# Mixer output placed later with second buffers, and column sums taken by the Gram products

## What was changed

In layer 0, `MIXED` lies seven steps behind `SECOND`, or eight where seven would fall on a `TOTAL` step; `rr` and the factor `ff` get two buffers, by the parity of the tile. The last `SECOND` is two steps earlier. The scaled rows of batch norm have a column of ones behind them (257 columns, a ring of seven), so that their Gram product carries the column sums, and the two products with one column go. In layer 1 each half of `z` is kept 129 columns apart with a column of ones; two Gram products of 129 columns replace two of 128, two of one column and one of 256 columns by ones for each tile. The rows of column sums that the product with ones had spread over all partitions are now made once, after the last tile: VectorE widens the sums and TensorE turns them (`mixer1_sums`).

```diff
 FACTORS = -(-T // SCALED)
-SECOND0, SECOND1 = FACTORS + 4, GR - 7
+SECOND0, SECOND1 = FACTORS + 4, GR - 9
 SECOND = [SECOND0 + o * (SECOND1 - SECOND0) // (T - 1) for o in range(T)]
 ...
 LENGTH = [b + 5 for b in SECOND]
-MIXED = [b + 6 for b in SECOND]
+MIXED = [b + 7 + (b + 7 in TOTAL) for b in SECOND]
 assert not set(TOTAL) & set(MIXED)
 ...
 YRING = 8
+HRING = YRING * D // (D + 1)
 assert all(N0[o + YRING] + 1 > PART0[p] + 7 for p, (lo, hi) in enumerate(PARTS) for o in range(lo, min(hi, T - YRING)))
 ...
         wc_, bd_, wres_, w1t_, w2t_, brow_, bres_, dw_, bn_, hh_, ks_, sq_, sqsum, oo_, osq_, rr_, ff_, y_, ust_, junk = areas(
-            KD * TD, KQ * P, 4 * D, KD * D, KD * D, 2 * D, D, KQ, 6 * KQ, 20 * P, 2 * P, 2 * KQ * P, P, 4 * P, 4 * P, 4 * P, 3 * P,
+            KD * TD, KQ * P, 4 * D, KD * D, KD * D, 2 * D, D, KQ, 6 * KQ, 20 * P, 2 * P, 2 * KQ * P, P, 4 * P, 4 * P, 8 * P, 3 * P,
             YRING * D, 2 * D, D, start=GATHER)
 ...
         hh = hh_.rearrange("p (s j n) -> p s j n", s=2, j=10)
-        ks, sq, oo, osq, rr, ff = (v3(a, P) for a in (ks_, sq_, oo_, osq_, rr_, ff_))
+        ks, sq, oo, osq, ff = (v3(a, P) for a in (ks_, sq_, oo_, osq_, ff_))
+        rr = rr_.rearrange("p (s j n) -> p s j n", s=2, j=4)
         bn = v3(bn_, KQ)
 ...
         Y, ust = v3(y_, D), ust_.rearrange("p (s k n) -> p s k n", s=2, k=KD)
-        hb = v3(y_, D)
+        hb = v3(y_[:, 0:HRING * (D + 1)], D + 1)
         gram, zz = v3(hh_[:, 0:KD * D], D), v3(sq_, TD)
 ...
         g1w1_, g1w2_, g1h_, g1b1_, g1row_, kvp_, vwb_, kwc_, z_, csq_, hst_, agg_ = areas(
-            KD * HID1, 8 * D, 2 * 8 * P, 8, D, 4 * D, 2 * D, 8, 3 * D, 2 * D, 3 * 4 * HEADS, 3 * D, start=GATHER)
+            KD * HID1, 8 * D, 2 * 8 * P, 8, D, 4 * D, 2 * D, 8, 3 * KD * (P + 1), 2 * D, 3 * 4 * HEADS, 3 * D, start=GATHER)
         g1w1, g1w2, g1h = v3(g1w1_, HID1), v3(g1w2_, D), g1h_.rearrange("p (s m n) -> p s m n", s=2, m=8)
-        zb, csq = v3(z_, D), v3(csq_, D)
+        zaug, csq = v3(z_, KD * (P + 1)), v3(csq_, D)
+        zs = z_.rearrange("p (s m n) -> p s m n", s=3, m=KD)
+        zb = zs[:, :, :, 0:P]
         hst = hst_.rearrange("p (s a h) -> p s a h", s=3, a=4)
 ...
                 act.wait_ge(S("mix_f"), o + 1)
-                nc.scalar.activation(ff[:, 2, :], ff[:, 0, :], ACT.Sqrt, scale=1e-30).then_inc(S("mix_eps"), 1)
+                nc.scalar.activation(ff[:, 2, :], ff[:, o % 2, :], ACT.Sqrt, scale=1e-30).then_inc(S("mix_eps"), 1)
 ...
                     act.wait_ge(S("sum"), MIXED[o - 1] + 1)
-                nc.scalar.activation(osq_, rr_, ACT.Square).then_inc(S("mix_osq"), 1)
+                nc.scalar.activation(osq, rr[:, o % 2, :, :], ACT.Square).then_inc(S("mix_osq"), 1)
 ...
                     act.wait_ge(S("m1_ss"), t - 1)
-                nc.scalar.activation(csq[:, t % 2, :], zb[:, t % 3, :], ACT.Square).then_inc(S("m1_sq"), 1)
+                nc.scalar.activation(v3(csq[:, t % 2, :], P), zb[:, t % 3, :, :], ACT.Square).then_inc(S("m1_sq"), 1)
 ...
             for m in range(KD):
-                nc.tensor.matmul(PS[:, 2 + m, 0:P], zeros[:, :], ident[:, :], start=True, stop=False, skip_group_check=True)
-                nc.tensor.matmul(PS[:, 2 + m, P:D], zeros[:, :], ident[:, :], start=False, stop=False, skip_group_check=True)
-            nc.tensor.matmul(PS[:, 2, D:D + KD], zeros[:, :], ident[:, 0:KD], start=False, stop=False, skip_group_check=True)
+                for at, n in ((0, P), (P, P), (D, 1)):
+                    nc.tensor.matmul(PS[:, 2 + m, at:at + n], zeros[:, :], ident[:, 0:n], start=at == 0, stop=False,
+                                     skip_group_check=True)
             before_pe(pe, 0)
 ...
                     pe.wait_ge(S("l0_hfree"), t - 1)
-                h = hb[:, t % YRING, :]
+                h = hb[:, t % HRING, :]
                 for k in range(KD):
 ...
                 for m in range(KD):
-                    nc.tensor.matmul(PS[:, 2 + m, 0:D], h[:, m * P:(m + 1) * P], h,
-                                     start=False, stop=False, skip_group_check=True)
-                    ins = nc.tensor.matmul(PS[:, 2, D + m:D + m + 1], h[:, m * P:(m + 1) * P], ones[:, 0:1],
+                    ins = nc.tensor.matmul(PS[:, 2 + m, 0:D + 1], h[:, m * P:(m + 1) * P], h,
                                            start=False, stop=False, skip_group_check=True)
 ...
                 for j in range(4):
-                    nc.tensor.matmul(mixed_rows(bank), rr[:, j, :], wres[:, j, :], start=j == 0, stop=j == 3)
-                nc.tensor.matmul(mixed_scalars(bank)[:, 1:2], ff[:, 0, :], ident[:, 0:1], start=True, stop=True)
+                    nc.tensor.matmul(mixed_rows(bank), rr[:, o % 2, j, :], wres[:, j, :], start=j == 0, stop=j == 3)
+                nc.tensor.matmul(mixed_scalars(bank)[:, 1:2], ff[:, o % 2, :], ident[:, 0:1], start=True, stop=True)
                 pe.wait_ge(S("mix_osq"), o + 1)
 ...
             stage_end(pe, 3)
-            for at in range(0, D, P):
-                nc.tensor.matmul(PS[:, 0, at:at + P], zeros[:, :], ident[:, :], start=at == 0, stop=False, skip_group_check=True)
-                nc.tensor.matmul(PS[:, 1, at:at + P], zeros[:, :], ident[:, :], start=at == 0, stop=False, skip_group_check=True)
-            nc.tensor.matmul(PS[:, 1, D:D + KD], zeros[:, :], ident[:, 0:KD], start=False, stop=False, skip_group_check=True)
+            for at, n in ((0, P), (P, P), (D, KD)):
+                nc.tensor.matmul(PS[:, 0, at:at + n], zeros[:, :], ident[:, 0:n], start=at == 0, stop=False, skip_group_check=True)
 ...
                 pe.wait_ge(S("m1_z"), t + 1)
-                z = zb[:, t % 3, :]
                 for m in range(KD):
-                    nc.tensor.matmul(PS[:, 0, m * P:(m + 1) * P], z[:, m * P:(m + 1) * P], z[:, m * P:(m + 1) * P],
-                                     start=False, stop=False, skip_group_check=True)
-                    nc.tensor.matmul(PS[:, 1, D + m:D + m + 1], z[:, m * P:(m + 1) * P], ones[:, 0:1],
-                                     start=False, stop=False, skip_group_check=True)
-                ins = nc.tensor.matmul(PS[:, 1, 0:D], ones[:, :], z[:, 0:D],
-                                       start=False, stop=False, skip_group_check=True)
+                    ins = nc.tensor.matmul(PS[:, 0, m * (P + 1):(m + 1) * (P + 1)], zb[:, t % 3, m, :],
+                                           zaug[:, t % 3, m * P:m * P + P + 1], start=False, stop=False, skip_group_check=True)
                 if t == T - 1:
-                    for b in range(2):
-                        nc.tensor.matmul(PS[:, b, 0:P], zeros[:, :], ident[:, :], start=False, stop=True,
-                                         skip_group_check=True)
-                    ins = nc.tensor.matmul(PS[:, 1, D:D + KD], zeros[:, :], ident[:, 0:KD], start=False, stop=True,
+                    ins = nc.tensor.matmul(PS[:, 0, 0:P], zeros[:, :], ident[:, :], start=False, stop=True,
                                            skip_group_check=True)
 ...
+            def mixer1_sums():
+                pe.wait_ge(S("m1_col"), 1)
+                for m in range(KD):
+                    ins = nc.tensor.matmul(PS[:, 1, m * P:(m + 1) * P], kt2[:, m, :], ident[:, :], start=True, stop=True)
+                ins.then_inc(S("m1_mm"), 1)
 ...
                     mixer1_pe(g - 3)
+                if g == T + 3:
+                    mixer1_sums()
                 for o in range(T):
 ...
             def scaled_row(t):
-                if t >= YRING:
-                    v.wait_ge(S("l0_g"), t - YRING + 1)
-                nc.vector.tensor_scalar(hb[:, t % YRING, :], X[:, t, :], rf0[:, t:t + 1], nf0[:, t:t + 1],
+                if t >= HRING:
+                    v.wait_ge(S("l0_g"), t - HRING + 1)
+                nc.vector.tensor_scalar(hb[:, t % HRING, 0:D], X[:, t, :], rf0[:, t:t + 1], nf0[:, t:t + 1],
                                         ALU.mult, ALU.add).then_inc(S("l0_hb"), 1)
 ...
                 v.wait_ge(S("gram_sb"), 1)
-                nc.vector.tensor_scalar(sc[:, 7, 0:KD], PS[:, 2, D:D + KD], 1.0 / N, None, ALU.mult).then_inc(S("gram_sb"), 1)
+                nc.vector.tensor_scalar(sc[:, 7, 0:KD], PS[:, 2:2 + KD, D], 1.0 / N, None, ALU.mult).then_inc(S("gram_sb"), 1)
                 v.wait_ge(S("bn_cw"), 1)
 ...
             def mixer_bound(o, bank):
-                nc.vector.tensor_scalar(ff[:, 0, :], bank[:, 3 * P:4 * P], 1.0 / A2, 1.0, ALU.mult, ALU.max)\
+                nc.vector.tensor_scalar(ff[:, o % 2, :], bank[:, 3 * P:4 * P], 1.0 / A2, 1.0, ALU.mult, ALU.max)\
                     .then_inc(S("mix_f"), 1)
 ...
             def mixer_divide(o):
-                at = hh[:, o % 2, :, :]
+                at, r = hh[:, o % 2, :, :], rr[:, o % 2, :, :]
                 v.wait_ge(S("mix_eps"), o + 1)
-                ch(nc.vector.tensor_tensor(rr, at[:, 6:10, :], ff[:, 2:3, :].to_broadcast((P, 4, P)), ALU.add))
```

(29 more changed lines are left out.)

## The program it belongs to

```python
# layer 0, one tile after another; h0 = log map of the normed rows
h = relu(batchnorm(h0 @ w_qkv))            # batch norm needs the mean and the Gram matrix of h0
...
vk = jnp.einsum('ngdl,ngel->ngde', v, k)   # L = 1 here
out = jnp.einsum('ngde,ngdl->ngdl', vk, q)
out = out / (jnp.sum(v, -1, keepdims=True) + ATT_EPS)
...
ft = conv1d(ft, w_res, pad=0) + b_res[None, :, None]
# layer 1; z = rows normalised within each of 8 heads
k, v = z * kw + kb, z * vw + vb
kv = jnp.einsum('bhnd,bhne->bhde', k, v) / N   # from z'z and the column sums of z
out = jnp.einsum('bhnd,bhde->bhne', q, kv)
```

## Baseline

| | |
|---|---|
| median of three runs | 1916.45 us (1908.52 to 1917.47) |
| profiled execution, its own time | 1920.97 us |
| span of its profile | 1919.2 us |
| TensorE matmul busy | 1559.3 us (81%) |
| VectorE busy | 975.5 us (51%) |
| GpSimd busy | 996.1 us (52%) |
| ScalarE busy | 634.8 us (33%) |
| mean granted TensorE clock | 0.858 of full |

### One profiled run, no edit

How to read it: one execution, slowest core, us unless ns; L and a number is a source line. 1 busy time by engine, 2 the same in 40 slices (tenths; PEclk the granted TensorE clock), 3 DMA queues, 4 the chain that set the end, 5 groups by cost and what they waited for, 6 DMA issues and landing times. The chain is left out here.

```text
span 1919.2 us, 29521 instructions
## 1 busy us (share of the span) xinstructions
PE 1559.3 (81%) x10110; PEld 1431.9 (75%) x10110; DVE 975.5 (51%) x2903; ACT 634.8 (33%) x1810; POOL 996.1 (52%) x970
## 2 busy tenths in 40 slices
PE   2998898888788771999759999989999737999960
PEld 1898887878778771777648988988889726999960
DVE  8226667676676755223355666432332165333437
ACT  2334454454445432343351220221212101333322
POOL 4557665665556531600027566777777434555423
PEclk9989888898888865999966776989999758999985
DMA  6223222222222211000043222343434292222233
GB/s 211 81 72 95 86 84 69 84 83 71 78 67 83 75 44 55 1 0 0 0 154 104 84 83 80 116 121 105 119 106 120 67 347 63 69 70 70 70 119 124
DMA packets 87206, 169.36 MB, mean 88 GB/s; under 512 B 20303, under 2 KB 49274, under 8 KB 87069
## 3 DMA queue, kind: packets, MB, share of 16 engines
q0 software_dynamic: 43776, 119.60, 21.4%
q1 hardware_dynamic: 42945, 47.39, 7.4%
q10 hardware_dynamic: 348, 0.60, 0.1%
HBM read 145.82 MB, written 21.70 MB: 87 GB/s over the span
## 5 line engine op out<-in xcount | busy, mean ns | idle before, releaser
L435 POOL DMA_INDIRECT work<-xs_table,tables x392 | 381.4, 973 | 333.2 <-issue 299.5
L435 POOL DMA_INDIRECT work<-xn_table,tables x392 | 400.2, 1021 | 284.6 <-PE PS L452 153.3
L448 PE MATMUL PS<-work 128*128 128x80 f32 x3136 | 445.6, 304 | 36.0 <-DVE work L1928 17.4
L448 PEld LDWEIGHTS PS<-work 128*128 128x128 f32 x3136 | 434.4, 220 | 45.2 <-issue 20.0
L461 DVE TENSOR_TENSOR big<-big,PS 128x240 f32 (+1 forms) x196 | 71.1, 363 | 295.6 <-PE PS L448 186.5
L897 ACT ACTIVATE work<-work,tables 128x80 f32<-128x80 bf16 x392 | 109.1, 351 | 225.7 <-DVE work L1761 225.6
L1058 ACT ACTIVATE work<-PS,work 128x128 f32<-128x128 f32 x200 | 56.4, 372 | 220.8 <-PE PS L1377 220.7
L1103 ACT ACTIVATE work<-PS,f0r 128x128 f32<-128x128 f32 x256 | 73.2, 369 | 155.2 <-PE PS L1477 155.2
L1477 PEld LDWEIGHTS PS<-tables,work 128*128 128x128 f32 x1024 | 121.0, 194 | 2.7 <-issue 1.1
L1477 PE MATMUL PS<-tables,work 128*128 128x128 f32 x1024 | 121.3, 277 | 0.7 <-DVE work L2150 0.7
L1489 PE MATMUL PS<-work 128*128 x512 | 119.4, 379 | 0.0
(11 more groups left out here) (424 smaller groups left out, 2658.4 us busy)
## 6 DMA issues: line engine op xcount, KB each, us to landing
big<-in_f_w SPq DMA_DIRECT2D x1, 8192.0 KB, 25.5
work<-in_f_w SPq DMA_DIRECT2D x1, 8192.0 KB, 34.7
work<-expert_rows SPq DMA_DIRECT2D x5, 1280.0 KB, 11.8
work<-xn_table,tables POOLq DMA_INDIRECT x392
work<-xs_table,tables POOLq DMA_INDIRECT x392
xn_table<-MB SPq DMA_DIRECT2D x5, 640.0 KB, 3.3
xs_table<-MB SPq DMA_DIRECT2D x5, 640.0 KB, 3.3
token_rows<-MB SPq DMA_DIRECT2D x5, 640.0 KB, 3.8
```

The lines of the kernel that those rows point to most:

```text
L435: nc.gpsimd.indirect_dma_start(out=gath[:, g % B, j, :], out_offset=None, in_=dram, in_offset=bass.IndirectOffsetOnAxis(ap=idx[:, GR - 1 - ...
L448: ins = nc.tensor.matmul(PS[:, 5 + g % 2, k * W:(k + 1) * W], gath[:, g % B, j, k * P:(k + 1) * P], oh[:, g % RINGS[layer], j, :], start=j ...
```

## Expected

TensorE was taken to bound both changed stretches. Gains of 60 + 10 + 13 + 22 - 2 = 103 us, less 10 to 15 for bursts, were taken as 90, giving 1826 us, range 1785 to 1868 us.

## On the chip

Faster: a run takes 6.6% less time than it did.

The changed kernel takes 1785.83 us (median of four runs, 1781.46 to 1792.46) against 1912.49 us before on the same chip: a ratio of 0.934, 95% interval 0.930 to 0.939, or 127 us less. The forecast was 1826 us, 90 us less.

The account below looks back on a forecast made before the run.

Parts of the forecast that it names:

- TensorE bounds both stretches, and the two waits lie on its path: 300 to 400 and 1000 to 1200 us: TensorE sets the pace; layer 0 waits for divide and squares cost it 82.8 us.
- 60 of the 82.8 us count, since VectorE will hold groups back: Layer 0 waits before output product and squares' products: 60 us won, as VectorE, 71% busy, sometimes delays the next group.
- A steadier clock is worth perhaps 10 us: Layer 0: without the gaps TensorE, granted a clock of only 0.88, holds the full level more often, perhaps 10 us.
- The batch-norm sums give 13 us: Batch-norm part: fifty one-column products go, 18 us at layer 1's price, estimated 13 us as the clock there is 1.00.
- Layer 1 gives 22 us less 2, as GpSimd will set the pace: Layer 1: 41.6 us of products go, 22 us counted because gathering sets the pace; new turn of sums costs about 2.
- Bursts take back another 10 to 15 us: Bursts on VectorE and GpSimd may take back 10 to 15 us of the summed 103 us gain; 90 taken.
- The case for slower: Odd strides slow VectorE, waits return elsewhere, lower clock stretches products: about 1935 us; chance of over 0.5% slower 0.04.

## Afterwards

### Why the prediction was right in direction and range, and 40 us short

The measured 1785.8 us lie 0.8 us inside the lower end of the range, so that the range held is partly luck.

**The main cause of the 127 us is that each tile's output product in layer 0 was placed a step or two later.** (The mixer work of the last tile also starts two steps earlier, that of the others in proportion; this was not run by itself.) With this and the second buffers alone, and the column sums as before, the kernel took 1818.2 us against 1912.0, 94 us less; with the column sums and second buffers but the old placement it took 1875.6 us, 36 us less. The placement acts in two ways on edge groups 8 to 98 of layer 0, where TensorE has the same products before and after: idle time fell by 51.6 us, and the products themselves ran 43.1 us shorter at a higher granted clock.

The steps of the prediction, one by one; their sizes are from the two profiles.

- **"TensorE bounds both stretches, and the two waits lie on its path."** Right. Waits of 44.1 us for VectorE's divide and 38.7 us for ScalarE's squares fell to 2.8 us in sum.
- **"60 of the 82.8 us count, since VectorE will hold groups back."** Nearly right: 51.6 us net. Of what came back, 16.0 us is one new wait, for VectorE's sums of squares before the product that totals them.
- **"A steadier clock is worth perhaps 10 us."** This term was mis-sized, and it is most of the shortfall: it was worth 43 us. The stretch stood 172 us at 1.2 GHz before and 71 us after. TensorE's busy time within those spells was 153.0 and 66.3 us. Counted at half, it leaves 439 us of busy time in the stretch in both kernels, and the same 439 us in the kernel with the placement alone and in the one with everything but the placement, so the clock accounts for the whole difference. With products of 240 and 256 columns put into the waits of the old kernel, the time at the lower level fell to 110 us and the kernel took 1896.6 us against 1912.0, although TensorE had 55 us more work. With products of 14 columns in the same waits (52 us of records), it was 152 us and the kernel took 1920.2 us. Between these two fillings, 42 us less at the lower level came with 17 us less busy time (552.8 to 535.4), 0.41 for one; from before to after it was 101.6 us and 43.1, 0.42 for one. The estimate could have been made from the profile before: the mean of the 128x256 output product was 435 ns where its median was 379, and a clock of 0.86 over 610 us says that some 170 us ran at half.
- **"The batch-norm sums give 13 us."** The products were priced well and the gain was not: their records add up to 13.8 us (0.28 us for one, at a clock of 1.00), but records of neighbouring products overlap, and TensorE's busy time in this stretch fell by only 8.5 us (50.53 to 42.01), which is what was won.
- **"Layer 1 gives 22 us less 2, as GpSimd will set the pace."** Right in its mechanism, a little low: 26.6 us. GpSimd's waits for TensorE fell from 31.5 to 0.3 us, and its busy and issue time now fill the stretch. TensorE's busy time fell by 34 us, of which 7.5 us turned into idle time; the lower clock took 106 us of these groups before and 68 after.
- **"Bursts take back another 10 to 15 us."** They did not. The new waits are counted in the 51.6 us already. So the misses are: clock 33 us and this deduction 13 us too little, layer 1 7 us too little, waits 8 us and batch norm 5 us too much; together 40 us too little.
- **The case for slower**, that odd strides of 257 and 129 columns slow VectorE and that waits come back under other names with a lower clock, found little: VectorE's busy time was 975.5 us before and 974.8 after, one wait of 16.0 us did come back, and the clock rose from 0.86 to 0.93.

On TensorE's clock the Trainium skill, "TensorE: Matmul & The Clock Gate", section "A second HAM failure mode: psum-queue depth-cycling", tells of a bf16 kernel in which frequent short idle times between groups of products made the clock swing between half and full rate and cost throughput. The traces of this fp32 kernel agree, with 23 spells at half rate over 90 edge groups before and 14 after.

### What to carry to other kernels

When TensorE waits in order for a slow chain on other engines, price the wait twice: its own length, and the half-rate time that the profile shows around it (here 0.4 us of gain for each us not spent at the lower clock). The second buffers alone left both waits (43.3 and 37.9 us) while their reader stood in the same place in the queue; moving the reader behind other ready work, with them, took both away. Once TensorE is relieved, look at the sum of busy and issue time of the engine that feeds it: in groups 1 to 29 of layer 1 it came to fill the stretch, so still fewer products there should bring nothing more (no run has tried it).

### What the runs showed of the hardware that was not expected

- Adding 55 us of wide products whose results nobody reads made the kernel 15 us faster (1896.6 against 1912.0 us). They are longer than the 36.6 us of idle time that went; what paid was the clock, with 172 us of the stretch at the lower level before and 110 with them.
- With 52 us of 14-column products in the waits, the stretch had 152 us at the lower level; with 55 us of products of 240 to 256 columns 110 us; with nothing 172 us (162 in the profile of another kernel with the same work and placement there). Zeros and weights as data came out close (110 and 103 us).
- In groups 1 to 29 of layer 1 the granted clock swings in a rhythm: 17 us at the full rate and 20.5 at half before, 17 and 14 after. The period is about six edge groups, the spacing at which the schedule places the 256-column products of the node network. All of these start in spells at the full rate, sixteen records in each. TensorE was busy 167 of 178 us there before, with no idle time longer than 1.6 us, and still stood at half rate for 106 us.
